# Products of the identity with itself, added on TensorE ahead of an attention stage and at the end of a row scatter

### What is the reference?

```python
h = concatenate([x @ W_tok + pe, txt], axis=1)           # 8 x 1536 x 128
# attention, 8 heads of 16, on a doubly normed h
content = einsum('bshd,bthd->bhst', q + u_bias, k)
pos     = rel_shift(einsum('bshd,thd->bhst', q + v_bias, pos))
attn    = softmax((content + pos) / sqrt(128), axis=-1)
h = h + einsum('bhst,bthd->bshd', attn, v).reshape(...) @ Wo.T + bo
# experts, on the normed h; i_max is the larger index of a token's two best
y = where(i_max == i, gelu(x @ W2[i] * (x @ W1[i])) @ W3[i], y)     # for each expert i
h = h + (y or x, weighted by the two softmax scores)
```

### What was edited?

Two loops of matmuls are added on TensorE. Each product takes the 128x128 half-precision identity as weights and as data and writes 128 columns of a PSUM bank; nobody reads the results. The first loop, 30 times 8 products, stands at the head of the attention stage, ahead of the waits for the tables and for the first unit's queries, and writes the three score banks. The second, 20 times 8 products, stands behind TensorE's two small steps of the routing stage, waits until the sixth and last use of ring buffer 0 (slab 20 of 0 to 23) has been scattered, and writes bank `bc`.

```diff
@@ attend_block, tensor engine
                 pe.sem_inc(s_pv, TURNS)
+                with pe.Fori(0, 30) as i:
+                    for n in range(8):
+                        pe.matmul(score[n % 3][:, 0:P], g.ident16[:, :], g.ident16[:, :], start=True, stop=True)
                 pe.wait_ge(g.s_tables, 16 * 5)
                 pe.wait_ge(s_kt, 32)
@@ route_block, tensor engine
                 pe.matmul(bp[:, NE:2 * NE], ones[:, :], sa[:, NG - 1, :], start=True, stop=True).then_inc(s_pre, 1)
+                pe.wait_ge(s_sc[0], 16 * TC * (NR // RING))
+                with pe.Fori(0, 20) as i:
+                    for n in range(8):
+                        pe.matmul(bc[:, 0:P], g.ident16[:, :], g.ident16[:, :], start=True, stop=True)
```

### What did one profiled run look like?

How to read it: one execution, slowest core, us unless ns; L and a number is a source line. 1 busy time by engine, 2 the same in 40 slices (tenths; PEclk the granted TensorE clock), 3 DMA queues, 4 the chain that set the end, 5 groups by cost and what they waited for, 6 DMA issues and landing times. The chain is left out here.

```text
span 4301.5 us, 93287 instructions
## 1 busy us (share of the span) xinstructions
PE 3868.7 (90%) x32414; PEld 2271.7 (53%) x32415; DVE 2712.8 (63%) x4755; ACT 1987.9 (46%) x3520; POOL 760.5 (18%) x778
## 2 busy tenths in 40 slices
PE   3999999999999999999999999999999999740698
PEld 2555545554555455555555455545554555440697
DVE  3666666666666666666666666666666666470243
ACT  1455545554555455544455455545554555320354
POOL 1111111111111111111111111111111111117444
PEclk8899999999999999999999999999999999865899
DMA  3011111110111111101110111101111000365321
GB/s 125 23 35 37 32 31 32 38 32 25 35 37 32 30 35 39 32 21 33 35 37 22 33 35 37 32 27 31 37 32 29 22 22 20 107 222 183 98 82 51
DMA packets 163881, 203.54 MB, mean 47 GB/s; under 512 B 35152, under 2 KB 125903, under 8 KB 162396
## 3 DMA queue, kind: packets, MB, share of 16 engines
q1 hardware_dynamic: 153612, 170.18, 13.5%
q0 software_dynamic: 9808, 27.37, 1.8%
HBM read 127.44 MB, written 85.46 MB: 49 GB/s over the span
## 5 line engine op out<-in xcount | busy, mean ns | idle before, releaser
L929 ACT ACTIVATE pt<-score 128x512 f32<-128x512 f32 x2304 | 1366.0, 597 | 1301.2 <-PE score L600 1281.3
L600 PE MATMUL score<-xh,kt 128*128 128x512 f16 (+9 forms) x7552 | 1829.2, 298 | 35.8 <-DMA xh<-nmh 29.8
L993 DVE TENSOR_REDUCE part_max<-pre 128x1 f32<-128x512 f32 x2304 | 1521.7, 687 | 385.5 <-PE pre L663 297.7
L600 PE MATMUL score<-xl,kt 128*128 128x512 f16 (+9 forms) x3776 | 1110.7, 297 | 0.0
L600 PEld LDWEIGHTS score<-xh,kt 128*128 128x128 f16 x7552 | 715.0, 97 | 465.6 <-DMA xh<-nmh 71.4
L663 PE MATMUL pre<-kt,xh 126*128 126x512 f16 (+10 forms) x4288 | 869.0, 284 | 22.6 <-ACT xh L887 12.3
L663 PEld LDWEIGHTS pre<-kt,xh 126*128 126x128 f16 (+1 forms) x4288 | 368.3, 106 | 419.0 <-DVE part_max L993 161.9
L610 PE MATMUL o_bank<-pt,vo 128*32 128x512 f32 x4608 | 534.2, 596 | 0.0
L1102 POOL TENSOR_TENSOR dgl<-dt,dgh 128x387 f16<-128x387 f32 x256 | 229.6, 897 | 1439.3 <-ACT dgh L891 1439.3
L1099 POOL TENSOR_TENSOR af<-ta,tb 128x512 f32<-128x512 f32 x192 | 243.1, 1267 | 1344.6 <-DVE tb L970 1316.7
L600 PEld LDWEIGHTS score<-xl,kt 128*128 128x128 f16 x3776 | 370.2, 98 | 205.8 <-issue 38.8
(11 more groups left out here) (224 smaller groups left out, 3795.7 us busy)
## 6 DMA issues: line engine op xcount, KB each, us to landing
kt<-k_parts SPq DMA_DIRECT2D x192, 96.0 KB, 3.0
routed_rows<-in_blank SPq DMA_DIRECT2D x64, 225.8 KB, 3.1
ex_rows<-routed_rows SPq DMA_DIRECT2D x56, 258.0 KB, 2.8
vo<-v_rows SPq DMA_DIRECT2D x64, 192.0 KB, 2.4
v_rows<-valsc SPq DMA_DIRECT2D x21, 512.0 KB
q<-q_parts SPq DMA_DIRECT2D x64, 96.0 KB, 2.1
xh<-q_parts SPq DMA_DIRECT2D x128, 48.0 KB, 2.9
xl<-q_parts SPq DMA_DIRECT2D x128, 48.0 KB, 2.2
```

The lines of the kernel that those rows point to most:

```text
L600: ins = pe.matmul(out[:, x - lo:y - lo], w, r, start=(i == 0), stop=(i == len(passes) - 1))
L929: act.activation(pt[:, TC * (m // TC % TURNS) + m % TC, :], score[m % 3][:, :], ACT.Exp).then_inc(s_exp, 1)
L993: dve.tensor_reduce(part_max[:, n:n + 1], pre[PLACE[n] % 2][:, :], AX.X, ALU.max).then_inc(s_max, 1)
```

### What were the times without the change?

| | us |
|---|---|
| time, median of 3 (lowest to highest) | 4303.94 (4303.39 to 4304.16) |
| the profiled execution's own time | 4303.27 |
| its span | 4301.5 |
| TensorE busy with matmuls | 3868.7 (90%) |
| VectorE busy | 2712.8 (63%) |
| ScalarE busy | 1987.9 (46%) |
| GpSimd busy | 760.5 (18%) |

### What happened to the run time?

The kernel needs nearly the same time, 0.22% more.

| | before | after |
|---|---|---|
| time, median of 16 (lowest to highest), us | 4303.43 (4301.64 to 4305.42) | 4312.77 (4310.18 to 4316.94) |
| the profiled execution's own time, us | 4303.27 | 4310.77 |
| its span, us | 4301.5 | 4309.1 |
| TensorE busy with matmuls, us | 3868.7 | 3896.0 |

The kernel became slower: ratio 1.0022, 95% interval 1.0014 to 1.0029, about 9 us.

The account below looks back on a forecast made before the run. The prediction took a chain between engines, not TensorE alone, to bound the kernel at both places. 14 us lost less 4 to 6 given back made 9 us longer, with 0 to 2 gained at the scatter: 4312 us, range 4303 to 4324.

Parts of the forecast that it names:

- Delay: Head of the attention stage: added products make preparation start at about 93 instead of 79 us, 14 us lost.
- the allowance for the branches: First loop, head of the attention stage: thirty back branches perhaps add 2 to 6 us to the products' 16 us.
- Return from the warm clock: Preparation in the attention stage: a faster TensorE shortens it a little, giving back 4 to 6 us.
- The sum: Whole kernel: 14 us lost before preparation, less 4 to 6 us given back, nets 9 us longer.
- The scatter loop: Row scatter: 160 products, 12 to 15 us, end near 4002; little warmth survives to the expert stage, 0 to 2 us gained.
- The way to the other side: Clock stays high through preparation into first scores, expert stage starts warm: 16 us back for 12 lost, 4300 us.

### Why was the prediction right, and where two of its terms were off?

**The main cause, shown.** The kernel became slower, 4303.43 to 4312.77 us, because 240 added products at the head of the attention stage take 15.3 us where TensorE had only 4 us to wait. The first query product moved from 4.05 to 15.48 us after the stage's opening, and the preparation of the first unit, with nothing to overlap with, moved behind it. Three kernels, timed beside the unchanged one at 4305.78 us, show it: with this loop alone 4313.25; with no products, but TensorE held by a wait for GpSimd so that the first query product came 7.9 us later, 4312.77; with the loop cut to 40 products, which about fill the wait, 4303.23. It is the time that the loop takes, not the products, that costs.

**Delay, predicted 14 us: 11.4 measured.** The prediction put one product at 0.114 us at the low clock and 0.055 at the full one, with a rise after about 5 us, 16 us in all, and took 2 of an allowance of 2 to 6 us for thirty back branches on top. The rates and the rise were nearly right: in the trace of the kernel after, products start 0.107 us apart up to the rise, 3.9 us into the loop, and 0.055 to 0.056 us apart behind it, and from the first added product to the first query product pass 15.26 us. The step that failed is the allowance for the branches, and in it the overlap. The trace shows the branches as instructions of TensorE's queue (count, then duration in ns: lowest, median, highest):

```profile
L790 PEldq ALU_OP  x30: 36/36/39, 74.6 to 88.9; - x30
L790 PEldq COMPARE_BRANCH  x30: 83/215/227, 74.7 to 89.0; - x30
```

Together the thirty branches took some 6 us, but they ran while products were under way: the 239 steps from product to product sum to 15.20 us, and those over the end of a turn are no longer than the others. By the Trainium skill, Advanced Engine Details and Errata, section Control Flow Timing, a compare-and-branch takes about 108 ns, an estimate of 3.2 us for thirty. The trace has 215 ns in the median, about twice that, and none of it is visible in the time of the loop. Of the 2.6 us that the delay was put too high, the allowance makes 2, and most of the rest is the clock, which rose sooner than was assumed.

**Return from the warm clock, predicted 4 to 6 us: 3.9 in the two traces, but placed elsewhere.** It was expected in the preparation. There it was 1.4 us (52.18 to 50.82): the clock stayed full for under 6 us of it and fell after TensorE had been busy for 1.82 us of 5, waiting for the other engines of the chain, and the mean over the preparation went from 0.60 only to 0.66. The size of this return is uncertain: in the four traces without the long loop the preparation took 52.18 to 54.00 us, in the two with it 50.82 and 50.40. The other 2.6 us came between the first score and the projection. About 1.2 of them can be read: the first scores ran 2.8 us at the low clock where it had been 5.2, and dense work at half rate loses half of the difference. The remaining 1.4 us are not explained; behind the first ten microseconds of the scores the mean granted clock was 0.99 in both traces. In the three other traced kernels without the long loop (the scatter loop alone, the wait for GpSimd, 40 products) this stretch was 3593.3 to 3594.2 us, and 3594.2 in the kernel before, with the long loop 3591.6 and 3592.4, so it may belong to the change.

**The sum.** 14 less 5 made 9; 11.4 less 3.9 makes 7.5, the 7.6 of the two spans but for 0.1 us elsewhere. Both terms were too large, by 2.6 and 1.1 us, and their errors cancelled in part. That the forecast of 9 us meets the 9.3 between the medians so closely is luck: the traced execution of the kernel after, 4310.77 us, was 2.0 us under its median, and what those 2 us are no trace shows.

**The scatter loop, predicted 0 to 2 us gained: none seen.** The 160 products behind the last use of a ring buffer ran as forecast, from 3995.83 for 11.28 us, and were over when the last scatter was issued at 4007.27. The clock was low again by 4011, and the expert stage's first product came at 4020.96. Its first twelve 256-column products took 2.74 us both before and after. With this loop alone the kernel took 4303.52 against 4305.78 us, ratio 0.9995 (0.9986 to 1.0004).

**The way to the other side**, which the prediction put at 4300 us, a clock that stays high through the preparation and a warm start of the expert stage, failed at both ends: it fell at 95.6 us, 5.7 after the first query product, and the expert stage started at 0.50.

### What carries over to other kernels?

Idle products that are to warm TensorE must end when the wait ends: count the pause from the trace first (here 4.05 us, against 15.3 us of products), and keep their time, at the low rate, within it. Look also at what follows. Here the full clock lasted 5.7 us into a chain that other engines pace and gave back a few microseconds, and with 14 us of waiting still to come it was gone before it could pay; no kernel of this case gained measurably from warmth. A hold without work, as long as the loop, is the quick experiment that parts the delay from the work; here it came out 3.2 us shorter than the loop, which is why a second kernel, with products and no delay, was needed beside it.

### What did the runs show of the hardware?

- A loop of eight matmuls a turn on TensorE has no visible cost per turn, although the branch at each turn's end took 0.215 us in the median: the 160 products of the scatter loop, in twenty turns, took 11.28 and 11.30 us in two traces, and at the full clock products of 128 columns started 0.055 to 0.056 us apart in both loops, over the ends of the turns as elsewhere. A turn of eight took 0.445 us there. At the start of the long loop, where a turn's products took 0.853 us at the low clock, the first branches started only 0.41 and 0.40 us apart: the branches ran ahead of the products. An estimate from these numbers is that turns whose products take less than 0.40 us would show the branch; no run here tried it.
- The preparation's length follows its mean granted clock in all six traces: 54.00 us at 0.53 (with the scatter loop alone), 52.86 at 0.56 (with the wait for GpSimd), 52.18 and 52.92 at 0.60 (the kernel before, and with 40 products), 50.82 at 0.66 (the kernel after), 50.40 at 0.69 (with the long loop alone). The first and the third have the same instructions there and differ by 1.8 us.
- Twelve 128x512 additions of GpSimd took 12.00 us back to back, 1.00 us each, where the kernel's own addition of that shape has a mean of 1.267 us. Standing close together is not the reason: where two of the kernel's own stand back to back they take 2.49 us. The twelve read one tile as both inputs and the kernel's own read two; whether that makes the difference no run shows.
